# A Swin block in fp32: Newton steps moved to GpSimd, the attention-to-MLP seam in a new order, lowering and exponent per quad

**Profile.** One profiled execution on the slowest core, in us unless ns is written; L12 is line 12 of the kernel. 1 busy time (PEld: TensorE's weight loads), 2 busy tenths in 40 slices (PEclk: granted clock), 3 DMA queues, 4 the chain that ended last, 5 costly groups with the idle time before them and its releaser, 6 DMA issues. The chain is left out here.

```text
span 134.6 us, 4135 instructions; the slowest of 8 cores (131.6 to 134.6 us)
## 1 busy us (share of the span) xinstructions
PE 112.3 (83%) x1682; PEld 87.9 (65%) x1682; DVE 104.2 (77%) x282; ACT 81.5 (61%) x155; POOL 66.4 (49%) x120
## 2 busy tenths in 40 slices
PE   6587798993999999599999699876099499999991
PEld 3056566772589877487877577764069488888890
DVE  4892299999979999989999899999506966846711
ACT  3113437774287974588767499627874288778730
POOL 6165337286364477255791664885820599000000
PEclk9999999999599999999999999999658999999999
DMA  4999500000000000000000000000000021120113
GB/s 116 193 297 356 190 7 0 0 5 0 0 5 2 7 0 5 0 0 7 0 5 0 0 5 5 0 0 0 0 5 0 2 63 58 58 61 30 36 58 117
DMA packets 3346, 5.70 MB, mean 42 GB/s; under 512 B 256, under 2 KB 2688, under 8 KB 3200
## 3 DMA queue, kind: packets, MB, share of 16 engines
q1 hardware_dynamic: 3328, 5.45, 13.4%
HBM read 3.88 MB, written 1.57 MB: 40 GB/s over the span
## 5 line engine op out<-in xcount | busy, mean ns | idle before, releaser
L420 POOL TENSOR_TENSOR lowered<-biased,row_top 128x768 f32<-128x768 f32 x16 | 23.6, 1472 | 28.2 <-DVE row_top L1012 28.2
L776 ACT ACTIVATE probs<-lowered 128x768 f32<-128x768 f32 x16 | 13.5, 844 | 14.7 <-POOL lowered L420 14.6
L499 PE MATMUL scores_ps<-k_blocks,qk_t 64*64 64x192 f32 x256 | 15.4, 360 | 5.6 <-DVE k_blocks L997 5.6
L750 ACT ACTIVATE probs_t<-probs_t_ps 128x384 f32<-128x384 f32 x32 | 13.9, 489 | 7.3 <-PE probs_t_ps L513 7.1
L997 DVE TENSOR_TENSOR k_blocks<-qk_t,scores_ps 128x768 f32<-128x768 f32 x16 | 15.1, 945 | 3.4 <-ACT qk_t L833 3.4
L1007 DVE TENSOR_TENSOR biased<-scores_ps,other_weights 128x768 f32<-128x768 f32 x16 | 15.2, 952 | 2.9 <-PE scores_ps L499 2.9
L1012 DVE TENSOR_REDUCE row_top<-biased 128x12 f32<-128x768 f32 x16 | 15.3, 953 | 0.6
L577 PEld LDWEIGHTS probs_t_ps<-other_weights,hidden 128*64 128x64 f32 x384 | 13.3, 137 | 2.3 <-issue 2.3
L529 PE MATMUL mixed_ps<-v_blocks,probs_t 128*64 128x34 f32 x384 | 13.7, 222 | 1.2 <-ACT probs_t L750 1.2
L529 PEld LDWEIGHTS mixed_ps<-v_blocks,probs_t 128*64 128x64 f32 x384 | 13.0, 138 | 2.2 <-issue 1.1
L1036 DVE TENSOR_TENSOR tokens_both<-pair_ps,tokens_both 64x512 fp32r<-64x512 f32 x16 | 11.0, 689 | 4.2 <-ACT tokens_both L786 4.0
(11 more groups left out here) (99 smaller groups left out, 217.1 us busy)
## 6 DMA issues: line engine op xcount, KB each, us to landing
x<-x_back SPq DMA_DIRECT2D x1, 1536.0 KB, 12.6
out<-x SPq DMA_DIRECT2D x8, 192.0 KB, 2.0
x_in<-x_front SPq DMA_DIRECT2D x3, 384.0 KB, 8.9
other_weights<-other SPq DMA_DIRECT2D x1, 472.0 KB, 7.8
x_in<-x_front SPq DMA_DIRECT2D x2, 192.0 KB, 2.9
first_weights<-first SPq DMA_DIRECT2D x1, 241.5 KB, 5.4
```

What stands on the lines that cost most here:

```text
L420: pool.tensor_tensor(lowered[:, p % 2, :, :], biased[:, p % 2, :, :], broadcast(row_top[:, p % 2, :], 2, TOK), ALU.subtract).then_inc(lowe ...
L499: mm = pe.matmul(scores_ps[TOK * b:TOK * b + TOK, a, at:at + HEADS * TOK], qk_t[rows, part, 0, pair, b, TOK * e:TOK * e + TOK], k_blocks[r ...
L750: act.activation(turned_probs_out(e), turned_probs(e), ACT.Copy).then_inc(probs_t_ok, 1)
L776: act.activation(probs[:, p % 2, :, :, :, :].rearrange("p e h a t -> p a (e h) t"), lowered[:, p % 2, :, :].rearrange("p (a eh) t -> p a e ...
```

**Starting point.**

| what | us |
|---|---|
| median of 3 runs | 135.93 (135.49 to 136.53) |
| the profiled execution, its own time | 136.41 |
| its span, slowest of 8 cores (core 1) | 134.6 (cores 131.6 to 134.6) |
| busy TensorE / VectorE / ScalarE / GpSimd | 112.3 / 104.2 / 81.5 / 66.4 |

**Reference program.**

```python
# x: (4, 128, 128, 48) fp32; windows of 8x8 tokens, 3 heads of 16, hidden 192
h = layernorm(x, norm1_g, norm1_b)            # then cut into windows of 64 tokens
q, k, v = split(hw @ qkv_w + qkv_b)
attn = softmax((q * SCALE) @ k.T + bias[None])     # 64x64 for each head
out = (attn @ v) @ proj_w + proj_b            # windows put back into the image
x = shortcut + out
h2 = layernorm(x, norm2_g, norm2_b)
return x + gelu(h2 @ fc1_w + fc1_b) @ fc2_w + fc2_b
```

**Change tried.**

1. The Newton steps of the norms 0 to 4 go from VectorE (`newton_root`, three operations) to GpSimd (`job_root`, four operations); the very first norm stays on VectorE. The norm before the last, like the last, now uses the power (`job_power`), so its guess on ScalarE is gone.
2. `lower` and `exp` become two operations each, one for each quad of the pair, and `turn_probs` waits for each quad alone.
3. At the seam: ScalarE loads the Gelu table right after the last exponent and does the first Gelus around the last copies of probabilities; TensorE does `fc2(0)` and the last projection ahead of `fc1_chunk(1, ...)`; VectorE takes the additions and statistics in another order, with `add_bias(0)` earlier and `tokens2_rest(2, 0)` after `add_mlp(0, 0)`.

```diff
@@ GpSimd
+            def job_root(norm):
+                guess, square, correction = (newton[:, f, :] for f in (1, 2, 3))
+
+                pool.wait_ge(guess_ok, norm + 2)
+                pool.tensor_tensor(square, guess, guess, ALU.mult).then_inc(root_step, 1)
+                pool.wait_ge(root_step, 3 * norm + 1)
+                pool.tensor_tensor(square, square, small[:, 7, :], ALU.mult).then_inc(root_step, 1)
+                pool.wait_ge(root_step, 3 * norm + 2)
+                pool.tensor_scalar(correction, square, -0.5, 1.5, ALU.mult, ALU.add).then_inc(root_step, 1)
+
+                pool.wait_ge(root_step, 3 * norm + 3)
...
+                pool.tensor_tensor(rstd[:, :], correction, guess, ALU.mult).then_inc(rstd_ok, 1)
...
-                wait(pool, probs_ok, p - 1)
-                pool.tensor_tensor(lowered[:, p % 2, :, :], biased[:, p % 2, :, :],
-                                   broadcast(row_top[:, p % 2, :], 2, TOK), ALU.subtract).then_inc(lowered_ok, 1)
+                wait(pool, probs_ok, 2 * (p - 1))
+                for e in range(2):
+                    pool.tensor_tensor(quad_of(lowered, p, e), quad_of(biased, p, e),
+                                       broadcast(row_top[:, p % 2, :].rearrange("p (a e h) -> p a e h", a=2, e=2)[:, :, e, :],
+                                                 3, TOK), ALU.subtract).then_inc(lowered_ok, 1)
...
                 lower(PAIRS * n)
+                if n == 0:
+                    job_root(0)
                 job_scale(n, 0)
...
                 lower(PAIRS * n + 3)
+                job_root(n + 1)
                 job_centre(n + 1, 1)
...
-            for norm in range(BATCHES + 1, LAST_NORM + 1):
+            for norm in range(POWERS_FROM, NORMS):
                 job_sums(norm)
+                job_power(norm)
                 for w in range(2):
                     job_centre(norm, w)
@@ TensorE
-                wait(pe, probs_ok, p + 1)
                 for e in range(2):
 
+                    wait(pe, probs_ok, 2 * p + e + 1)
...
             turn_heads(single_ps, 1)
 
+            wait(pe, hidden_ok, CHUNKS)
+            fc2(0)
+
+            wait(pe, heads_t_ok, 2 * BATCHES)
+            project_heads(mixed_ps, 0)
+            project_heads(single_ps, 1)
+
             wait(pe, tokens2_t_ok, 2)
             wait(pe, tokens2_block_ok, 2)
             for chunk in range(CHUNKS):
                 fc1_chunk(1, 1, chunk)
 
-            wait(pe, heads_t_ok, 2 * BATCHES)
-            project_heads(mixed_ps, 0)
-            project_heads(single_ps, 1)
-
             wait(pe, normed2_ok, 3)
             turn_tokens2(2)
-            wait(pe, hidden_ok, CHUNKS)
-            fc2(0)
@@ ScalarE
-                wait(act, lowered_ok, p + 1)
-                act.activation(probs[:, p % 2, :, :, :, :].rearrange("p e h a t -> p a (e h) t"),
-                               lowered[:, p % 2, :, :].rearrange("p (a eh) t -> p a eh t", a=2), ACT.Exp
-                               ).then_inc(probs_ok, 1)
+                for e in range(2):
+                    wait(act, lowered_ok, 2 * p + e + 1)
+                    act.activation(probs[:, p % 2, e, :, :, :].rearrange("p h a t -> p a h t"),
+                                   quad_of(lowered, p, e), ACT.Exp).then_inc(probs_ok, 1)
...
             exp(pairs - 1)
+
+            act.preload_act_table_set("gelu_and_others")
+            gelu(0, 0, 0)
             probs_t_out(pairs - 1, 0)
             probs_t_out(pairs - 1, 1)
+            gelu(0, 0, 1)
+            gelu(0, 0, 2)
 
             wait(act, turned2, 2)
             tokens2_out(1)
-
-            root_guess(back_norm(2))
-
-            act.preload_act_table_set("gelu_and_others")
-            for chunk in range(CHUNKS):
-                gelu(0, 0, chunk)
             heads_out(single_ps, 2 * BATCHES - 1)
@@ VectorE
-                if first:
-                    newton_root(0, rstd[:, :])
...
-                newton_root(n + 1, rstd[:, :])
-
+
+            add_proj(BATCHES - 2, single_ps, 1)
             late_stats(BATCHES - 2, 0)
+            late_stats(BATCHES - 2, 1).then_inc(stats_ok, 1)
             normalise(pairs - 2)
-            add_proj(BATCHES - 2, single_ps, 1)
-            late_stats(BATCHES - 2, 1).then_inc(stats_ok, 1)
             normalise(pairs - 1)
             tokens2_rest(1, 1)
-            newton_root(back_norm(2), rstd[:, :])
+            add_bias(0)
             add_proj(BATCHES - 1, mixed_ps, 0)
             late_stats(BATCHES - 1, 0)
             add_proj(BATCHES - 1, single_ps, 1)
             late_stats(BATCHES - 1, 1).then_inc(stats_ok, 1)
-            tokens2_rest(2, 0)
...
-            add_bias(0)
             dve.wait_ge(biased2_ok, 1)
             dve.wait_ge(fc2_mm, 1)
             add_mlp(0, 0)
+            tokens2_rest(2, 0)
```

More of the change, by code:

```diff
@@ L178, in swin_block @@
         newton_step = sem("newton_step")
+        root_step = sem("root_step")
         rstd_ok = sem("rstd_ok")
@@ L225, in swin_block @@
         NORM_STEPS = 10
-        LAST_NORM = 2 * BATCHES - 2
+        NORMS = 2 * BATCHES - 1
+        POWERS_FROM = NORMS - 2
         FIRST_STEPS = 7
@@ L346, in turned_probs_out, with quad_of @@
             return probs_t[:, e, :, :].rearrange("p h q -> p (h q)")
+        def quad_of(rows, p, e):
+            return rows[:, p % 2, :, :].rearrange("p (a e h) t -> p a e h t", a=2, e=2)[:, :, e, :, :]
         def qk_of(bank):
@@ L394, in job_centre, with job_power @@
                 centre(pool, norm_source(norm), slice(WIN * w, WIN * w + WIN), small_step)
+            def job_root(norm):
[7 more added lines that the diff above has]
+                pool.wait_ge(root_step, 3 * norm + 3)
+                if norm < BATCHES:
+                    wait(pool, normed_ok, 2 * norm)
+                else:
+                    pool.wait_ge(normed2_ok, 2 * (norm - BATCHES + 1))
+                pool.tensor_tensor(rstd[:, :], correction, guess, ALU.mult).then_inc(rstd_ok, 1)
+            def job_power(norm):
+                pool.wait_ge(small_step, NORM_STEPS * norm + 8)
+                pool.wait_ge(normed2_ok, 2 * (norm - BATCHES + 1))
+                for half in range(2):
+                    js = slice(HALF * half, HALF * half + HALF)
+                    pool.tensor_tensor(windows(rstd[:, :])[:, :, js], windows(small[:, 7, :])[:, :, js],
+                                       windows(minus_half[:, :])[:, :, js], ALU.pow).then_inc(power_ok, 1)
             def job_scale(norm, half):
                 pool.wait_ge(small_step, NORM_STEPS * norm + 10)
-                if norm < LAST_NORM:
+                if norm < POWERS_FROM:
                     pool.wait_ge(rstd_ok, norm + 2)
                 else:
-                    pool.wait_ge(power_ok, half + 1)
+                    pool.wait_ge(power_ok, 2 * (norm - POWERS_FROM) + half + 1)
                 if norm < BATCHES - 1:
@@ L943, in _ @@
             dve.tensor_tensor(variance, scaled, spread, ALU.add).then_inc(first_step, 1)
[L946 to L964, removed]
+            guess, square, correction = (newton[:, f, :] for f in (1, 2, 3))
+            dve.wait_ge(guess_ok, 1)
+            dve.tensor_tensor(square, guess, guess, ALU.mult).then_inc(newton_step, 1)
+            dve.wait_ge(newton_step, 1)
+            dve.scalar_tensor_tensor(correction, square, -0.5, variance, ALU.mult, ALU.mult).then_inc(newton_step, 1)
+            dve.wait_ge(newton_step, 2)
+            dve.scalar_tensor_tensor(first_rstd[:, :], correction, 1.5, guess, ALU.add, ALU.mult).then_inc(rstd_ok, 1)
             dve.wait_ge(rstd_ok, 1)
@@ L1005, in top @@
                 wait(dve, scores_mm, p + 1)
-                wait(dve, lowered_ok, p - 1)
+                wait(dve, lowered_ok, 2 * (p - 1))
                 dve.tensor_tensor(biased[:, p % 2, :, :].rearrange("p (ae h) t -> p ae (h t)", h=HEADS),
@@ L1073, in late_stats, with add_mlp, add_bias @@
                 return take_stats(x2_batch(n).rearrange("p a j c -> p (a j) c"), groups)
+            def add_mlp(n, half):
+                tokens = x2_half(n, half)
+                dve.tensor_tensor(tokens, fc2_ps[half][:, 0:HALF * C2].rearrange("p (j a c) -> p j a c", j=HALF, a=2),
+                                  tokens, ALU.add).then_inc(out_ok, 1)
+            def add_bias(n):
+                wait(dve, normed2_ok, 2 * n + 2)
+                residual = x2_batch(n).rearrange("p a j c -> p (a j) c")
+                dve.tensor_tensor(residual, residual, broadcast(fc2_bias, 1, GROUPS), ALU.add).then_inc(biased2_ok, 1)
             mask_k(0, first_qk_ok, 1)
```

**Estimate beforehand.** VectorE and TensorE were taken to share the limit through the attention, with TensorE busy to the end from the MLP loop on. Sum: 135.9 - 4.0 (attention) - 3.0 (seam 3.3, less 0.3 for clock) = 128.9 us, range 126.3 to 132.2.

**Outcome.** New time over old: 0.9549, so faster.

The changed kernel took 129.91 us (median, 129.50 to 130.42) against 136.23 us for the kernel before beside it: a ratio of 0.9549, 95% interval 0.9457 to 0.9641, so 6.3 us faster. The forecast was 128.9 us with a range of 126.3 to 132.2.

What follows compares the result with a forecast made beforehand.

Steps and rivals of the forecast that it cites:

- The Newton steps delay the masked keys and so TensorE; taking them off VectorE gives 4.0 us.: Attention: of TensorE's 5.6 us waiting for masked keys, 1.2 us return at each of three batch borders, 0.4 in the first batch.
- GpSimd pays off the path.: Attention: GpSimd takes on the Newton steps, but idles 28.2 us for the row maximum, so the extra work costs no time.
- Two lowerings in place of one, 0.19 us more for each pair, lie off the path.: Attention, GpSimd: a lowering of 1472 ns becomes two of at most 829 ns, without lengthening the path.
- The seam gives 3.3 us, the idle time of TensorE until the first Gelu.: Between attention and MLP loop: fc2(0) and the projection fill TensorE's 3.31 us gap, so the loop begins about 3.3 us sooner.
- A new gap may move the fall of the clock into the loop; 0.3 us off.: MLP loop: the granted clock of 0.5 to 0.8 near the seam may move into the loop, costing 0.3 us.
- The sum.: Whole kernel: 135.9 us less 4.0 and 3.0 us gives 128.9 us.

**Why the prediction was right, and which term was off.**

The change took 129.91 us against 136.23 us, 6.3 us less; 128.9 us was forecast. The main cause, shown by runs: in the attention, VectorE's Newton operations on 16 columns lasted up to 0.84 and 0.75 us because each has two inputs in SBUF and was held up until GpSimd's current operation ended; with them moved to GpSimd the attention fell from 72.7 to 68.1 us (median of the cores; 71.85 to 67.74 us on cores that kept the full clock). At the seam, the new order together with VectorE's freed time brought 18.2 down to 13.6 us. The MLP loop gave 1.5 us back (25.5 to 27.0) to a lower granted clock.

- *The Newton steps delay the masked keys and so TensorE; taking them off VectorE gives 4.0 us.* Right. With the Newton steps alone moved, the attention fell 4.3 us and the kernel's time to 0.9684 of before (0.9643 to 0.9726). At the full clock the whole change gave 4.1 us. The 4.0 us were counted as 1.2 us at each of three batch borders and 0.4 us in the first batch. On core 2, which had the full clock there in both executions, the bias additions of the last pair of a batch and of the first pair of the next lay 4.98, 5.47 and 5.47 us apart and now lie 3.8 us apart at each border; the interval behind each border grew from 3.80 to 3.96 us. That leaves 1.0, 1.5 and 1.5 us, and 0.1 us in the first batch. A border gave more than the 1.16 us wait that was read, because TensorE had two shorter waits in the same round, 0.26 and 0.21 us, and the three went together; the first batch gave less.
- *Why those operations were long* the prediction left open, and it is the real mechanism. In the kernel before, the first ended at 52.39 us and GpSimd's lowering at 52.36; the second ended at 53.17 and GpSimd's centring at 53.15. With one-input operations in their places, the Newton correction left out, they took 0.16 to 0.17 us inside GpSimd's lowering and the kernel's time came to 0.9666 of before (0.9609 to 0.9723). At the full clock the attention then took 68.2 us, 3.6 us less than before, where moving the steps gave 4.1: so seven eighths of the gain were this wait and the rest the operations themselves. (By the medians over the cores, which take in how many of them had a stretch of the lower clock, it is 3.3 of 4.3.) The trace agrees with the Trainium skill, "SBUF — State Buffer", section "Who interferes with whom": a VectorE instruction with two SBUF inputs contends with a GpSimd instruction that reads SBUF, since "its second input comes through the shared read interface". Beside one GpSimd operation, the power, the changed kernel shows otherwise; it is told at the end.
- *GpSimd pays off the path.* Right. It gained 9.4 us of busy time and still idled 20.2 us for the row maximum.
- *Two lowerings in place of one, 0.19 us more for each pair, lie off the path.* Right, and the earlier exponent of the first quad, for which the sum had no term, brought nothing that the times show. Splitting the lowering and the exponent alone gave 1.0004 of the time before (0.9964 to 1.0044), and the change without the split 0.9541 beside 0.9549 with it.
- *The seam gives 3.3 us, the idle time of TensorE until the first Gelu.* It gave 4.6 us, and not as counted. The gap of 3.3 us closed, but the one ahead of the MLP loop grew from 1.73 to 2.66 us, so idling fell by only 2.4 us. The rest was the clock, for which the seam had no term: behind the old gap TensorE was granted 0.50 for about 4 us, in which the second fc1 and part of the projection ran, and the new order keeps the full clock there. On core 3 the same matmuls (second fc1, projection, turn of the third half, first fc2) took 7.50 us before (94.77 to 102.27 us) and 5.38 us now (91.40 to 96.78). The order alone did not suffice. With it and the Newton steps still on VectorE the seam took 15.9 us on six of eight cores and the kernel 0.9934 of the time before: VectorE was 0.7 us late with the divided attention outputs (`heads`), and six cores then ran at the half clock for another 1.6 us.
- *A new gap may move the fall of the clock into the loop; 0.3 us off.* This is the term that failed in size: the mechanism was named, but it cost 1.5 us. TensorE idled 2.66 us ahead of the loop, and on all eight cores the loop then began at 0.50. With three matmuls of zeros in that gap, the loop took 25.5 us on all cores and the kernel's time was 0.9446 of before (0.9392 to 0.9500), about 1.4 us below the changed kernel at 0.9549; each of its four executions was faster than each of the changed kernel's.
- *The sum.* By stages the gain is 4.6 + 4.6 - 1.5 = 7.7 us against 7.0 in the forecast: the terms missed by +0.6, +1.3 and -1.2 us, so that their errors partly cancelled. The measured 6.3 us is smaller than 7.7 because the slowest core sets the time. That the sum came out within 1.0 us of the result is therefore in part luck. In the profiled executions its last addition ended at 132.17 us before (core 1) and at 126.22 us in the changed kernel (core 3), 6.0 us earlier. Core 3 began its first score matmul 0.4 us later than core 1 had, and its attention took 70.15 us, only 3.0 us less than core 1's 73.11. Both had a stretch of the lower clock (core 3 was granted 0.79 of the clock from 33 to 41 us), which cost core 1 1.3 us against the cores with the full clock and core 3 2.4 us.

**What to carry to other kernels.**

A tiny VectorE operation that lasts many times its size, and ends just when a GpSimd operation ends, is a wait that the profile counts as busy time: give it one SBUF input, or move it to GpSimd, before cutting its work. When work is reordered to close one gap on TensorE, price the gap that remains at the clock as well: here 2.66 us of idling cost another 1.5 us afterwards, and filling it with dead matmuls was worth more than splitting 16 lowerings. Two parts of a change can need each other: the seam's order was worth 0.7% alone, and the two together 4.6% where the Newton steps alone gave 3.2%.

**What was unexpected of the hardware.**

- A difference of 0.7 us in a wait of TensorE went with several microseconds of the lower clock, and not in the same way on all cores: with the seam's order alone, cores 0 and 5 kept the full clock there and six cores did not, though TensorE's waits on core 3 and core 0 agree to 0.01 us; with the change less the split of lowering and exponent, three of eight cores kept it through a gap of the same length. What tells these cores from the others was not tried.
- GpSimd's power on 16 columns, in two operations of 8, took 3.3 to 3.6 us together (3.8 us with the seam's order alone), where a multiplication on 16 columns took 0.22 us. It lay off the path.
- Not every operation of GpSimd holds VectorE up. In the changed kernel VectorE's bias addition of 128x768 with two SBUF inputs took 0.96 us at 92.76 us, in the middle of GpSimd's power (91.63 to 95.21 us), and 0.95 to 0.96 us with GpSimd idle; beside GpSimd's scaling of 128x384, in the kernel before, the same addition took 1.37 us (111.15 us on core 3). The power itself waited: its second operation started inside the addition, took 1.95 us instead of 1.64 to 1.67, and ended 1.50 us after the addition on each of the eight cores. That would fit a power that reads its inputs first and then computes for 1.5 us without reading; no run tried it.
- The wait goes the other way too. A GpSimd multiplication on 16 columns that takes 0.22 us took 0.81 us where it started 0.24 us into a bias addition with two SBUF inputs, and ended 0.08 us after it (103.97 and 104.21 us on core 3 in the kernel before).
